# Attention outputs leave the loop undivided: four transposes, a reciprocal and a multiply per group against a division in the next stage, with reciprocals spread through memory

## The chip, the cores and the metric

One NeuronCore of a Trainium2 chip. The metric is the device time of one execution of the whole program in microseconds, the median of several runs. Five engines run in parallel, each through its own instruction list, and wait for each other on semaphores: TensorE (PE; its weight loads are shown as PEld), VectorE (DVE), ScalarE (ACT), GpSimd (POOL) and SyncE (SP), which here only issues DMAs.

## The reference

Four layers on x, 4 x 512 tokens x 512 features. Each adds an attention-like term and a feed-forward term of the normalised x. The change touches the attention of layers 2 and 3, causal softmax attention with 32 heads of 16 features:

```python
scores = einsum("bhsd,bhtd->bhst", q, k) / 4      # after rotary encoding
scores = where(causal, scores, -inf)
out = einsum("bhst,bhtd->bhsd", softmax(scores), v)
y = out.reshape(b, s, 512) @ w_o                  # added to x, with the feed-forward term
```

Layer 2 has 8 key and value heads, each shared by four query heads, and layer 3 has 32. The feed-forward term of layer 2 is a dense product with x, masked by rows; that of layer 3 is a mixture of 16 experts, two per token, and a shared expert.

## The kernel before

The whole network is one program, a sequence of stages, each a block in which the five engines have their own lists. A stage ends only when all its DMAs have landed. Names of tiles carry the stage as a prefix: d_ is the attention of layer 2, g_ that of layer 3, e_ the output stage of layer 2 (here *output stage 2*, `Finish2` and `finish2`), h_ the output stage of layer 3 (*output stage 3*, `Final` and `finish3`). c_ and f_ are scratch arrays in memory.

**`attend`** runs once per layer over 32 groups: 4 batch entries x 8 groups of four heads (NB, NG, GH). Features and scores are arranged with the key position on the partitions, so that scores come as pS[key, query]. ScalarE turns them into PT = exp(pS). The softmax needs the maximum of each query's row; it is found from a second product with the query on the partitions (pX, line 2138), which VectorE reduces under the mask (line 2079). The negated maxima are split into a high and a low part (MN, `split`), transposed on TensorE (`turn_maxima`, pM), copied by ScalarE (MR) and sent by a DMA on ScalarE's queue into the last rows of QS (line 2010), where the score product of the *next* group adds them. The product of the maxima is done two groups ahead. It comes in eleven units (MAXIMA), 0 to 10: four of one head x 512 columns, four of one head x 384, two of two heads x 256, one of four heads x 128. Units alternate between the two halves of pX; `tops` waits at unit u until VectorE has reduced unit u-2 (`top_ready`). Scores come in six units (SCORES) through two halves of pS, released by `exp_ready`.

The values of group n-1 are multiplied in group n (`values`, line 2177). V carries a column of ones, so that pV holds, for head h, 16 feature rows at partition 32h and the row of sums at 32h+16, with the query along the free dimension. ScalarE copies pV to OV (`out_rows`, line 2019), after its third exponential. Then follow `turn_out` (four transposes of OV into pM, line 2188, between units 8 and 9 of the maxima), `normalise` on VectorE (a reciprocal of 128x16 sums, line 2099; a multiply of 128x256, line 2104; between the last maxima and `split`), and a store of AO to o_d by SP (line 1930), 256 bytes in a row. SP's list per group: the value load (waits for the last value product, `pv_done`), two loads of QS and four of KS (wait for the last score unit), the store (waits for `out_ready`). In layer 2 GpSimd zeroes the masked corner of PT (line 2054); in layer 3 TensorE adds a mask product to the scores instead (line 2154). During the last four groups ScalarE's queue loads what the output stage needs first (`following.load`).

**`finish2`** runs over the 4 batch entries. TensorE transposes O (16 transposes, line 2394, through pT and ScalarE's copies to OT), then multiplies XT with W (16 products, 32 passes, line 2400) and OT with WO (32 passes, line 2404) into the same pO; VectorE adds each of four tiles to X (line 2380), and ScalarE's queue stores X, 1 MB. In the last entry VectorE first computes the statistics and the norm for the next stage, whose transposes TensorE does between the tiles. **`finish3`** is alike: a product with the shared expert's H (line 2630), the transposes of O in four units of four per entry, spread between products and partly done for the next entry (line 2611), the turned gates (line 2619), WO (line 2641), and a small bias product (line 2644). VectorE adds the gathered expert rows, eight per entry, before it adds pY.

Of the kernel before, what the change touches and what calls it, by code (L numbers as in the profile page):

```python
# [15 lines left out]
P = 128  # L16
D = 512
# [1841 lines left out]
def attend(nc, tag, nk, entry, o_d, following=None, select=False):  # L1859
# [8 lines left out]
    with ExitStack() as ctx:  # L1868
# [42 lines left out]
        o_psum = sem("o_psum")  # L1911
        rec_ready = sem("rec_ready")
        out_ready = sem("out_ready")
# [13 lines left out]
        o_g = o_d.rearrange("b p t g m -> b g p t m")  # L1927

        def store_o(sp, i, one, g):
            sp.dma_start(o_g[bass.ds(one, 1), bass.ds(g, 1)].rearrange("b g p t m -> (b g p) t m"),  # L1930
                         AO[i][:].rearrange("p t j d -> p t (j d)")).then_inc(o_stored[i], 16)

# [31 lines left out]
        def _(sp):  # L1964
# [3 lines left out]
            def turn(i, r, n):  # L1968
                if from_group(n, 1):
                    last = n - 1  # L1970
                    if isinstance(n, int):
                        G4, G1, one, g = n + NBUF, n + 1, last // NG, last % NG
                    else:
                        G4, G1 = sp.snap(n + NBUF), sp.snap(n + 1)
                        one, g = sp.snap((NBUF * r + i - 1) // NG), sp.snap((NBUF * r + i - 1) % NG)
# [17 lines left out]
            sp.wait_ge(out_ready, NGR)  # L1993
            store_o(sp, (NGR - 1) % 2, (NGR - 1) // NG, (NGR - 1) % NG)
            for i in range(NBUF):
                sp.wait_ge(loaded[i], 16 * NL * (NGR // NBUF))
            for i in range(2):
                sp.wait_ge(o_stored[i], 16 * (NGR // 2))
                sp.wait_ge(v_loaded[i], 16 * (NGR // 2))

        @block.scalar
        def _(act):
# [11 lines left out]
            def out_rows(n):  # L2014

                act.wait_ge(pv_done, n)
                if from_group(n, 2):
                    act.wait_ge(o_psum, n - 1)
                act.activation(OV[:], pV[:], ACT.Copy).then_inc(ov_ready, 1)

            def turn(i, r, n):
                if from_group(n, 2):
                    act.wait_ge(pv_done, n - 1)
                for u, (j, heads) in enumerate(SCORES):
# [6 lines left out]
                    if u == 2 and from_group(n, 1):  # L2031
                        out_rows(n)
                if following and isinstance(n, int) and n >= NGR - 4:
                    for e in range(2):
                        act.wait_ge(o_stored[e], 16 * NG // 2)
# [4 lines left out]
            out_rows(NGR)  # L2040
# [25 lines left out]
        def _(dve):  # L2066
# [28 lines left out]
            def normalise(i, n, stores):  # L2095

                dve.wait_ge(o_psum, n)
                sums = pM[:].rearrange("p (m d) -> p m d", d=2 * HD)
                dve.reciprocal(RC[:], sums[:, :, HD]).then_inc(rec_ready, 1)
                dve.wait_ge(rec_ready, n)  # L2100

                if from_group(n, 3):
                    dve.wait_ge(o_stored[i % 2], 16 * stores)
                dve.tensor_tensor(AO[i % 2][:].rearrange("p t j d -> p (t j) d"), sums[:, :, 0:HD],
                                  RC[:].unsqueeze(2).to_broadcast([P, NT * GH, HD]),
                                  ALU.mult).then_inc(out_ready, 1)
# [15 lines left out]
            normalise(NGR - 1, NGR, (NGR - 1) // 2)  # L2122

        @block.tensor
        def _(pe):
# [54 lines left out]

            def turn_out(n):

                pe.wait_ge(ov_ready, n)
                if from_group(n, 2):
                    pe.wait_ge(out_ready, n - 1)
# [1084 lines left out]
```

## Time and profile before

| | |
|---|---|
| time, median of 3 runs | 2168.38 us (2165.75 to 2168.88) |
| the profiled execution | 2169.09 us, its span 2167.3 us |
| granted TensorE clock, mean | 0.959 |
| busy: PE, DVE, ACT, POOL | 2032.1, 1190.4, 711.9, 419.1 us |
| DMA | 278.92 MB, mean 129 GB/s |
| attention of layer 2 (d_) | 755 to 1084 us, PE 98% busy, DVE 79%, DMA engines 77% |
| output stage 2 (e_) | 1087 to 1213 us, PE 97% busy, DMA engines 36% |
| attention of layer 3 (g_) | 1704 to 2053 us, PE 99% busy, DVE 72%, DMA engines 69% |
| output stage 3 (h_) | 2056 to 2167 us, PE 96% busy, DMA engines 54% |
| issue of one DMA on SP: key load, store of AO | 0.37 and 0.56 us |

Times in the profile are microseconds from the start of the span. Busy time of TensorE is modelled at the ends of instructions, and an instruction's start is the better mark. A label in square brackets at the end of a row says how long the engine was idle before it and what released it.

### The profile page before, as it was taken

What the parts mean: (1) busy time and instruction counts of PE and PEld (TensorE: products, weight loads), DVE (VectorE), ACT (ScalarE), POOL (GpSimd) and SP (SyncE); (2) the same over time, 40 slices, a digit from 0 to 9 for tenths busy, and PEclk for the clock granted to TensorE, in tenths of its full rate; (3) what the DMA queues carried; (4) which work ended last, traced back from release to release, by engine and by line L of the source; (5) the groups of instructions that cost most, each with busy time, mean ns of one, the idle gap of its engine ahead of it and who ended that gap; (6) DMA issues with size and microseconds to landing.
All of it is one profiled execution on the core that took longest, in us unless ns stands there. A gap on an engine that the chain in (4) does not pass through costs nothing. (4 is left out here: it accounts for less than half of the span.)

```text
span 2167.3 us, 30680 instructions
## 1 busy us (share of the span) xinstructions
PE 2032.1 (94%) x9509; PEld 1155.7 (53%) x9510; DVE 1190.4 (55%) x3849; ACT 711.9 (33%) x1202; POOL 419.1 (19%) x611
## 2 busy tenths in 40 slices
PE   7999999899879699999999999995999899999999
PEld 4444444355545356666544444443666577777644
DVE  1446364787757478888601355423333577777432
ACT  1111111254412146666600122210223355555510
POOL 1000000114325212222321122202443100000050
PEclk9999999999989879999999999997999699999999
DMA  7030101112126767887752345379554477777582
GB/s 297 0 121 0 59 21 38 59 48 102 59 90 168 174 97 136 131 137 134 183 219 97 117 151 172 118 238 287 146 145 145 80 129 133 128 135 134 151 278 90
DMA packets 144872, 278.92 MB, mean 129 GB/s; under 512 B 56973, under 2 KB 67349, under 8 KB 131894
## 3 DMA queue, kind: packets, MB, share of 16 engines
q1 hardware_dynamic: 129942, 233.36, 42.6%
q0 software_dynamic: 6560, 21.50, 3.8%
q10 hardware_dynamic: 8272, 22.88, 3.0%
q8 instruction: 47, 0.77, 0.2%
q14 instruction: 51, 0.42, 0.1%
HBM read 188.22 MB, written 85.26 MB: 126 GB/s over the span
## 5 line engine op out<-in xcount | busy, mean ns | idle before, releaser
L2079 DVE CUSTOM_DVE_ANT_0 g_MS<-g_pX,g_MASK 128x256 f32<-128x256 f32 (+3 forms) x512 | 231.1, 489 | 79.5 <-PE g_pX L2138 74.8
L2079 DVE CUSTOM_DVE_ANT_0 d_MS<-d_pX,d_MASK 128x256 f32<-128x256 f32 (+3 forms) x512 | 228.6, 489 | 51.7 <-PE d_pX L2138 43.9
L2027 ACT ACTIVATE g_PT<-g_pS 128x1024 f32<-128x1024 f32 (+1 forms) x192 | 166.0, 882 | 76.3 <-PE g_pS L2154 75.3
L1826 PE MATMUL f_pA<-f_W,f_XT 128*128 128x512 f32 x384 | 175.8, 600 | 5.3 <-PEq L2305 5.3
L2027 ACT ACTIVATE d_PT<-d_pS 128x1024 f32<-128x1024 f32 (+1 forms) x192 | 162.2, 882 | 56.5 <-PE d_pS L2151 56.4
L2138 PE MATMUL d_pX<-d_KS,d_QS 96*128 96x256 f32 (+3 forms) x512 | 158.1, 382 | 16.2 <-DVEq L2071 13.7
L2138 PE MATMUL g_pX<-g_KS,g_QS 96*128 96x256 f32 (+3 forms) x512 | 156.2, 379 | 6.4 <-DVEq L2071 3.7
L2151 PE MATMUL g_pS<-g_QS,g_KS 104*128 104x256 f32 (+3 forms) x512 | 136.2, 345 | 0.5 <-ACT g_PT L2027 0.2
L2138 PEld LDWEIGHTS d_pX<-d_KS,d_QS 96*128 96x128 f32 x512 | 86.2, 199 | 83.4 <-issue 38.4
L2054 POOL TENSOR_SCALAR_AFFINE_SELECT d_PT<-d_PT 128x512 f32<-128x512 f32 x128 | 81.0, 634 | 255.7 <-ACT d_PT L2027 255.7
L2138 PEld LDWEIGHTS g_pX<-g_KS,g_QS 96*128 96x128 f32 x512 | 89.0, 200 | 70.8 <-issue 48.5
L505 PE MATMUL a_pO<-a_MW,a_SG 128*128 128x512 f32 x256 | 119.8, 604 | 0.0
L2151 PE MATMUL d_pS<-d_QS,d_KS 104*128 104x256 f32 (+3 forms) x512 | 116.9, 331 | 2.5 <-DMA d_QS<-d_MR 1.1
L480 PE MATMUL a_pQ<-a_XT,a_WQ 128*128 128x512 f32 x256 | 115.6, 594 | 0.0
L1826 PEld LDWEIGHTS f_pA<-f_W,f_XT 128*128 128x128 f32 x384 | 69.5, 192 | 77.4 <-issue 77.4
L1826 PE MATMUL c_pA<-c_W,c_XT 128*128 128x512 f32 (+1 forms) x256 | 99.7, 530 | 8.0 <-PEq L695 8.0
L2998 PE MATMUL j_pU<-m_W,j_XT 128*128 x392 | 99.7, 399 | 2.6 <-issue 2.6
L412 DVE SCALAR_TENSOR_TENSOR a_XR<-a_pO,a_RD,a_XR 128x512 f32<-128x512 f32 x128 | 92.1, 747 | 12.3 <-PE a_pO L505 8.8
L2998 PEld LDWEIGHTS j_pU<-m_W,j_XT 128*128 128x128 f32 x392 | 72.3, 194 | 44.7 <-issue 36.4
L2151 PEld LDWEIGHTS g_pS<-g_QS,g_KS 104*128 104x128 f32 x512 | 90.0, 196 | 6.7 <-ACT g_PT L2027 2.9
L2154 PE MATMUL g_pS<-g_MB,g_identb 128*128 128x128 f32 (+2 forms) x352 | 91.3, 259 | 0.0
L2151 PEld LDWEIGHTS d_pS<-d_QS,d_KS 104*128 104x128 f32 x512 | 83.9, 194 | 13.0 <-ACT d_PT L2027 4.9
(381 smaller groups left out, 3386.3 us busy)
## 6 DMA issues: line engine op xcount, KB each, us to landing
d_QS<-c_q SPq DMA_DIRECT2D x64, 256.0 KB, 4.4
d_KS<-c_k SPq DMA_DIRECT2D x128, 128.0 KB, 5.7
g_QS<-f_q SPq DMA_DIRECT2D x64, 256.0 KB, 4.4
g_KS<-f_k SPq DMA_DIRECT2D x128, 128.0 KB, 5.6
m_W<-in_w SPq DMA_DIRECT2D x12, 1024.0 KB, 19.3
j_ys<-j_Y SPq DMA_DIRECT2D x48, 256.0 KB, 3.2
f_v<-f_V SPq DMA_DIRECT2D x4, 1088.0 KB, 4.6
g_V<-f_v SPq DMA_DIRECT2D x32, 136.0 KB, 2.1
```

Of the source, the lines that this page charges most:

```text
L412: dve.scalar_tensor_tensor(X[:, t], pO[:, t], RD[:, h % 2, t:t + 1], X[:, t], ALU.mult, ALU.add).then_inc(drained, 1)
L480: ins = pe.matmul(pQ[:, 0], WQ[:, c, h * P:(h + 1) * P], XT[:, c], start=(c == 0), stop=(c == KC - 1))
L505: pe.matmul(pO[:, t], SG[:, h % NSG, t * P:(t + 1) * P], MW[:, h], start=True, stop=True).then_inc(out_psum, 1)
L1826: ins = pe.matmul(pA[:, t % 2, m, 0:width], XT[b % 2][:, c, t * P:(t + 1) * P], W[:, c, at:at + width], start=(c == 0), stop=(c == KC - 1))
L2027: act.activation(PT[i % 2][:, heads[0]:heads[-1] + 1, OFF[j]:OFF[j] + N], scores_of(u), ACT.Exp, scale=SCALE).then_inc(exp_ready, 1)
L2054: pool.affine_select(diagonal, diagonal, [[0, GH], [1, P]], ALU.is_ge, 0.0, base=0, channel_multiplier=-1).then_inc(kept, 1)
L2079: ins = dve.tensor_tensor_reduce(MS[:, u % (2 * GH), e * N:(e + 1) * N], maxima_of(i * TOPS, u)[:, e], MASK[:, S - N:S], 1.0, -BIG, ALU.ad ...
L2138: ins = pe.matmul(out[:, e], QS[i][0:SM - 2 * GH, h, t * P:N], KS[i][0:SM - 2 * GH, h, 0:N], start=(e == 0), stop=(e == len(heads) - 1))
L2151: ins = pe.matmul(out[:, f], KS[i][:, heads[f], j * P:(j + 1) * P], QS[i][:, heads[f], j * P:S], start=(f == e), stop=select and f == e + ...
L2154: ins = pe.matmul(out[:, e:e + together, 0:P], identb[:], MB[:].unsqueeze(1).to_broadcast([P, together, P]), start=False, stop=True)
L2998: ins = pe.matmul(pU[:, i % 2, 0:2 * P], XT[i % 2][:, c], W12[:, bass.ds(e, 1), c].rearrange("p e m -> p (e m)"), start=(c == 0), stop=(c ...
```

## The change

OV, in two buffers, is stored as it is: four DMAs of 16 feature rows and one of the four rows of sums, 2 KB in a row, features on the partitions. `turn_out`, `normalise` and the tiles AO and RC are gone. `turn_maxima` now waits only for the copy of the maxima before. In the output stages O comes in with features on the partitions, so that its transposes and ScalarE's copies to OT go. A new class `Heads` loads the sums of a batch entry (32 heads x 512, as 128x128), takes reciprocals on VectorE, stores them to r_d, loads each of them to the 16 partitions of its head (four loads of 8 heads, RB, 1 MB in all), and VectorE multiplies O by RB in four pieces, whose completion TensorE awaits ahead of the WO products. In `finish2` the reciprocals of an entry stand in VectorE's list behind the additions of the entry before, and ahead of the statistics of the last entry; in `finish3` they are taken an entry ahead. The diff, cut to its core:

```diff
@@ attend @@
-        OV = sb("OV", [P, S])
-        RC = sb("RC", [P, NT * GH])
-        AO = [sb(f"AO{i}", [P, NT, GH, HD]) for i in range(2)]
+        OV = [sb(f"OV{i}", [P, S]) for i in range(2)]
...
+        def store_o(sp, i, G):
+            for h in range(GH):
+                at = 2 * HD * h
+                sp.dma_start(o_g[bass.ds(G, 1), h].rearrange("g d n -> (g d) n"),
+                             OV[i][at:at + HD]).then_inc(o_stored[i], 16)
+            sp.dma_start(s_g[bass.ds(G, 1)].rearrange("g h n -> (g h) n"),
+                         OV[i][HD::2 * HD]).then_inc(o_stored[i], 16)
...
                 if from_group(n, 1):
-                    sp.wait_ge(out_ready, n)
-                    store_o(sp, (i - 1) % 2, one, g)
+                    sp.wait_ge(ov_ready, n)
+                    store_o(sp, (i - 1) % 2, last)
...
-            def out_rows(n):
+            def out_rows(i, n, stores):
                 act.wait_ge(pv_done, n)
-                if from_group(n, 2):
-                    act.wait_ge(o_psum, n - 1)
-                act.activation(OV[:], pV[:], ACT.Copy).then_inc(ov_ready, 1)
+                if from_group(n, 3):
+                    act.wait_ge(o_stored[i % 2], OST * stores)
+                act.activation(OV[i % 2][:], pV[:], ACT.Copy).then_inc(ov_ready, 1)
...
-                if from_group(n, 1):
-                    normalise(i - 1, n, 2 * r + (i - 1) // 2)
-                if more(n, 2):
                     split(n + 2)
...
                 pe.wait_ge(m_split, g + 1)
-                if from_group(g, 3):
-                    pe.wait_ge(out_ready, g - 2)
+                if from_group(g, 1):
+                    pe.wait_ge(m_ready, g)
...
                 beside((8,))
-                if behind:
-                    turn_out(n)
                 beside((9,))
@@ new class Heads @@
+    def load_sums(self, sp, b):
+        if b >= 2:
+            sp.wait_ge(self.r_stored[b % 2], 16 * (b // 2))
+        sp.dma_start(self.SU[b % 2][:], self.s_d[b].rearrange("h (k n) -> (h k) n", n=P)).then_inc(self.s_loaded[b % 2], 16)
+
+    def reciprocals(self, dve, b):
+        dve.wait_ge(self.s_loaded[b % 2], 16 * (b // 2 + 1))
+        dve.reciprocal(self.SU[b % 2][:], self.SU[b % 2][:]).then_inc(self.r_ready, 1)
+
+    def spread(self, sp, b):
+        sp.wait_ge(self.r_ready, b + 1)
+        sp.dma_start(self.r_d[b].rearrange("h (k n) -> (h k) n", n=P), self.SU[b % 2][:]).then_inc(self.r_stored[b % 2], 16)
+        sp.wait_ge(self.r_stored[b % 2], 16 * (b // 2 + 1))
+        if b >= 2:
+            sp.wait_ge(self.scaled, (b - 1) * KC)
+        per = P // HD
+        for c in range(KC):
+            sp.dma_start(self.RB[b % 2][:, c], self.r_d[b, c * per:(c + 1) * per].unsqueeze(1).to_broadcast([per, HD, S])
+                         ).then_inc(self.r_loaded[b % 2], 16)
+
+    def scale(self, dve, b):
+        dve.wait_ge(self.loaded[b % 2], 16 * (b // 2 + 1))
+        dve.wait_ge(self.r_loaded[b % 2], 16 * KC * (b // 2 + 1))
+        for c in range(KC):
+            dve.tensor_tensor(self.O[b % 2][:, c], self.O[b % 2][:, c], self.RB[b % 2][:, c], ALU.mult).then_inc(self.scaled, 1)
@@ finish2 @@
         def _(sp):
+            heads.load_sums(sp, 0)
+            heads.spread(sp, 0)
             front.load_rows(sp, 1)
-            front.load_heads(sp, 1)
+            heads.load(sp, 1)
+            heads.load_sums(sp, 1)
             following.load_weights(sp)
             shared.load_router(sp)
+            heads.spread(sp, 1)
             for b in range(2, NB):
                 sp.wait_ge(y_stored[b % 2], 16)
                 front.load_rows(sp, b)
-                front.load_heads(sp, b)
+                heads.load(sp, b)
+                heads.load_sums(sp, b)
+                heads.spread(sp, b)
...
         def _(dve):
             for b in range(NB):
+                heads.reciprocals(dve, b)
+                heads.scale(dve, b)
                 if b == NB - 1:
                     following.statistics(dve, 0)
...
-                for c in range(KC):
-                    if c >= 2:
-                        pe.wait_ge(ot_ready, b * KC + c - 1)
-                    for t in range(NT):
-                        ins = pe.transpose(pT[:, c % 2, t * P:(t + 1) * P], O[b % 2][:, t, c * P:(c + 1) * P], ident[:])
-                    ins.then_inc(ot_psum, 1)
...
-                pe.wait_ge(ot_ready, b * KC + KC)
+                pe.wait_ge(heads.scaled, b * KC + KC)
@@ finish3 @@
         def _(sp):
+            for b in range(2):
+                heads.load_sums(sp, b)
+            heads.spread(sp, 0)
             for b in range(NB):
                 if b + 1 < NB:
                     if b:
                         sp.wait_ge(y_psum, b * NT)
                         sp.wait_ge(stored[(b + 1) % 2], 16 * NT)
+                        heads.load_sums(sp, b + 1)
                     final.load_rows(sp, b + 1)
+                    heads.spread(sp, b + 1)
...
+            heads.reciprocals(dve, 0)
             for b in range(NB):
                 gates(b)
+                heads.scale(dve, b)
+                if b + 1 < NB:
+                    heads.reciprocals(dve, b + 1)
```

## Rows read from the trace of the kernel before

**Rows 1.** Table of stretches: busy us (count) by engine, TensorE's granted clock, DMA share, GB/s
```profile
774.00:1084.00 310.00, 304.59 (x2272) 192.96 (x2272) 244.83 (x1100) 192.74 (x255) 87.19 (x133) 0.98 0.77 137
```

**Rows 2.** Timeline of one group of the first attention stage: start, us, engine, line, operation
```profile
918.50 0.56 DVE L2079 CUSTOM_DVE_ANT_0 d_MS<-d_pX,d_MASK 128x384 f32<-128x384 f32 x1 [0.28 <-PE d_pX L2138]
...
919.12 0.30 PEld L2138 LDWEIGHTS d_pX<-d_KS,d_QS 96*128 96x128 f32 x2
...
920.02 0.42 DVE L2079 CUSTOM_DVE_ANT_0 d_MS<-d_pX,d_MASK 128x256 f32<-128x256 f32 x1
...
920.50 0.52 PEld L2138 LDWEIGHTS d_pX<-d_KS,d_QS 96*128 96x128 f32 x4
```

**Rows 3.** Timeline of the head of that stage, maxima alone
```profile
762.75 0.42 DVE L2079 CUSTOM_DVE_ANT_0 d_MS<-d_pX,d_MASK 128x256 f32<-128x256 f32 x1
...
763.24 0.93 PEld L2138 LDWEIGHTS d_pX<-d_KS,d_QS 96*128 96x128 f32 x4 [0.55 <-DVE d_MX L2079]
```

**Rows 4.** Timeline of one group of the second attention stage
```profile
1883.10 0.55 DVE L2079 CUSTOM_DVE_ANT_0 g_MS<-g_pX,g_MASK 128x384 f32<-128x384 f32 x1
...
1883.98 0.30 PEld L2138 LDWEIGHTS g_pX<-g_KS,g_QS 96*128 96x128 f32 x2
...
1884.19 0.42 DVE L2079 CUSTOM_DVE_ANT_0 g_MS<-g_pX,g_MASK 128x256 f32<-128x256 f32 x1
...
1884.77 0.65 PEld L2138 LDWEIGHTS g_pX<-g_KS,g_QS 96*128 96x128 f32 x4
```

**Rows 5.** Timeline of the first attention stage: value products' weights, and a late group
```profile
798.06 0.13 PEld L2177 LDWEIGHTS d_pV<-d_PT,d_V 128*17 128x17 f32 x8 [0.36 <-issue]
...
807.47 0.13 PEld L2177 LDWEIGHTS d_pV<-d_PT,d_V 128*17 128x17 f32 x8 [0.37 <-issue]
...
911.55 0.73 PE L2151 MATMUL d_pS<-d_QS,d_KS 104*128 104x512 f32 x2 [0.42 <-DMA d_QS<-d_MR]
...
1056.05 0.13 PEld L2177 LDWEIGHTS d_pV<-d_PT,d_V 128*17 128x17 f32 x8 [0.36 <-issue]
```

**Rows 6.** Timeline of output stage 2: turns, products, statistics and norm of the last batch
```profile
1087.30 3.74 PE L2394 MATMUL e_pT<-e_ident,e_O 128*128 128x128 f32 x16 [3.94 <-PEq L1868]
...
1105.84 13.90 PE L2404 MATMUL e_pO<-e_WO,e_OT 128*128 128x512 f32 x32
...
1119.57 1.04 PE L2394 MATMUL e_pT<-e_ident,e_O 128*128 128x128 f32 x8
...
1122.54 1.88 PE L2400 MATMUL e_pO<-e_W,e_XT 128*128 128x512 f32 x4
...
1181.26 2.47 DVE L1121 BATCH_NORM_STATS2 f_MOM<-f_X 128x6 f32<-128x512 f32 x4
...
1185.48 1.92 DVE L1135 TENSOR_SCALAR f_XN<-f_X,f_MV,f_RS 128x512 f32<-128x512 f32 x4 [1.14 <-POOL f_RS L1116]
```

**Rows 7.** The chain that ended last, output stage 3: start, us, engine, tile, line
```profile
2066.91 3.43 PE h_pY L2641 x8
...
2075.50 0.44 PE h_pT L2611 x4
```

**Rows 8.** DMA issues: queue, count, KB of one, median us from issue to landing
```profile
d_KS<-c_k SPq DMA_DIRECT2D x128, 128.0 KB, 5.7
...
c_o<-d_AO SPq DMA_DIRECT2D x32, 128.0 KB, 5.9
...
out<-h_X SPq DMA_DIRECT2D x16, 256.0 KB, 2.0
e_XT<-c_xt SPq DMA_DIRECT2D x3, 1024.0 KB, 4.8
...
h_X<-x SPq DMA_DIRECT2D x3, 1024.0 KB, 11.9
```

**Rows 9.** VectorE's groups by form: busy us, mean ns of one, idle before
```profile
L379 DVE TENSOR_TENSOR a_SG<-a_RL,a_EX 128x512 f32<-128x512 f32 x32 | 21.9, 684 | 4.8 <-ACT a_EX L322 4.8
...
L2099 DVE RECIPROCAL d_RC<-d_pM 128x16 f32<-128x16 f32 x32 | 8.1, 254 | 15.8 <-PE d_pM L2188 15.8
```

More of the change, by code:

```diff
@@ L2093, in split @@
                 dve.wait_ge(m_split, g + 1)
[L2095 to L2106, printed above, removed]
             def turn(i, r, n):
@@ L2249, in _, with __init__, complete, load @@
             ins.then_inc(pv_done, 1)
-            turn_out(NGR)
+class Heads:
+    def __init__(self, nc, sb, sem, heads_d):
+        self.o_d, self.s_d, self.r_d = heads_d
+        self.O = [sb("O0", [P, KC, S])]
+        self.loaded = [sem("o_loaded_even"), sem("o_loaded_odd")]
+    def complete(self, sb, sem):
+        self.O.append(sb("O1", [P, KC, S]))
+        self.SU = [sb(f"SU{i}", [P, P]) for i in range(2)]
+        self.RB = [sb(f"RB{i}", [P, KC, S]) for i in range(2)]
+        self.s_loaded = [sem("s_loaded_even"), sem("s_loaded_odd")]
+        self.r_ready = sem("r_ready")
+        self.r_stored = [sem("r_stored_even"), sem("r_stored_odd")]
+        self.r_loaded = [sem("r_loaded_even"), sem("r_loaded_odd")]
+        self.scaled = sem("scaled")
+    def load(self, eng, b):
+        eng.dma_start(self.O[b % 2][:], self.o_d[b].rearrange("c p n -> p c n")).then_inc(self.loaded[b % 2], 16)
+    def load_sums(self, sp, b):
[20 more added lines that the diff above has]
+            dve.tensor_tensor(self.O[b % 2][:, c], self.O[b % 2][:, c], self.RB[b % 2][:, c], ALU.mult).then_inc(self.scaled, 1)
@@ L2270, in __init__ @@
         self.XT = [sb("XT0", [P, KC, S])]
-        self.O = [sb("O0", [P, NT, D])]
+        self.heads = Heads(nc, sb, sem, heads_d)
         self.w_in = sem("w_in")
@@ L2286, in load @@
             self.load_rows(eng, 0)
-            self.load_heads(eng, 0)
+            self.heads.load(eng, 0)
     def load_rows(self, sp, b):
@@ L2319, in finish2 @@
         XT.append(sb("XT1", [P, KC, S]))
-        O = front.O
-        O.append(sb("O1", [P, NT, D]))
-        OT = sb("OT", [P, KC, S])
+        heads = front.heads
+        heads.complete(sb, sem)
+        O = heads.O
         pT = ps("pT", [P, 2, S])
         pO = ps("pO", [P, NT, S])
-        w_ready, loaded, o_loaded = front.w_ready, front.loaded, front.o_loaded
-        ot_psum = sem("ot_psum")
-        ot_ready = sem("ot_ready")
+        w_ready, loaded = front.w_ready, front.loaded
         out_psum = sem("out_psum")
@@ L2453, in __init__ @@
         self.H = [sb("H0", [P, 2, S])]
-        self.O = [sb("O0", [P, NT, D])]
+        self.heads = Heads(nc, sb, sem, heads_d)
         self.w_in = sem("w_in")
@@ L2457, in __init__ @@
         self.h_loaded = [sem("h_loaded_even"), sem("h_loaded_odd")]
-        self.o_loaded = [sem("o_loaded_even"), sem("o_loaded_odd")]
     def load_rows(self, sp, b):
-        sp.dma_start(self.O[b % 2][:], self.o_d[b].rearrange("p t g m -> p t (g m)")).then_inc(self.o_loaded[b % 2], 16)
+        self.heads.load(sp, b)
         sp.dma_start(self.H[b % 2][:], self.hs_d[b]).then_inc(self.h_loaded[b % 2], 16)
@@ L2539, in _ @@
             for b in range(NB):
[L2540 to L2544 removed]
+                act.wait_ge(turn_psum, b + 1)
+                act.activation(GTT[:, b % 2], pT[0:GC, b % 2], ACT.Copy).then_inc(gtt_ready, 1)
         @block.gpsimd
```

113 lines of the change are left out of this document (32 added, 81 removed).

## The prediction

> **What bounds the kernel now.** I read four views, in this order. The table of stretches first: in the first attention stage TensorE is busy 305 of 310 us at a granted clock of 0.98 (near its upper level, 2.4 GHz) [rows 1]; the second attention stage (1712 to 2053 us) and the two output stages look alike. So an instruction taken from TensorE looks like time saved. But busy ends are modelled, so the timelines had to say whether TensorE, in such a stretch, runs its next instruction because it is free or because another engine has just let it.
>
> Second, the timeline of one group. The maxima go through two buffers of pX: unit u of a group's eleven can be multiplied once VectorE has reduced unit u-2. Count units from 0: 4 to 7 have 384 columns, 8 and 9 two heads of 256, 10 four heads of 128. In [rows 2] VectorE's reduction of unit 6 starts at 918.50, takes 0.56 and ends at 919.06; TensorE loads weights for unit 8 at 919.12. VectorE's second half of unit 8 ends at 920.02+0.42 = 920.44; TensorE's load for unit 10 is at 920.50. The same 0.06 to 0.07 us stands at the head of the stage, where TensorE has nothing else to do and certainly waits: 762.75+0.42 = 763.17, then 763.24, marked as released by VectorE [rows 3]. So in the first attention stage TensorE enters unit 8 and unit 10 exactly when VectorE permits. The four transposes of the outputs (L2188) stand between these two points in TensorE's program, in time that it would partly spend waiting.
>
> In the second attention stage mask products are added to TensorE's list, and it is later than VectorE: unit 7 is reduced by 1883.10+0.55 = 1883.65, so unit 9 could load at 1883.72, but loads at 1883.98, after the transposes [rows 4]. There 0.26 us is really to be had.
>
> Third, the spacing of groups in the first attention stage, by the value products of each group: 798.06 to 807.47 is 9.41 us, but from 798.06 to 1056.05, 27 groups, the mean is 9.56 [rows 5]. The difference, 257.99 - 27 x 9.41 = 3.9 us, sits ahead of a group's first score product, and the row at 911.55 names its releaser: the DMA that spreads the maxima (MR) into QS.
>
> **The change part by part.** *Attention, TensorE and VectorE.* Per group four transposes, a reciprocal and a multiply go. First stage: between units 8 and 10 TensorE's own work shrinks by the slot of four transposes (0.44 us where nothing stands beside them [rows 7]), but VectorE's chain (data of unit 8, two reductions, 0.07) stays, so unit 10 moves from 920.50 to about 920.51: gain 0. VectorE's saved 0.7 us lies after unit 10, ahead of unit 0, whose successor needs it only 1 us later: 0. Bounds: 0 to 0.44 a group. Second stage: unit 9 moves by 0.26 and everything behind it too; unit 10 may load at 1884.19+0.42+0.07 = 1884.68 and would ask at 1884.77-0.26 = 1884.51 for weights, which are loaded ahead under the mask product, so that this costs nothing. 30 groups have maxima beside them: 30 x 0.26 = 7.8 us (bounds 5 and 13).
>
> *Attention, DMA and queues.* One store of 128 KB per group in pieces of 256 bytes becomes five on SP's queue, in rows of 2 KB: 512 pieces become 68. The old store took a median of 5.9 us to land [rows 8] and is in flight just when the maxima's DMA is; with it gone I expect that DMA to be in time, which gives back the 3.9 us (bounds 0 and 3.9). Four more issues at about 0.45 us each stand behind the key loads and ahead of the value load on SP; SP has that time, as the value load waits for the last value product, which comes 3 us later. ScalarE's copy now waits for the store of two groups before: landed long since. Handing over to the next stage: transposes, reciprocal and multiply (1.5 us) leave the tail, four further issues (1.8 us) enter it: loss 0.3, twice, 0.6 us (bounds +1 and -3).
>
> *Output stage 2.* Removed from TensorE per batch: 16 transposes with their waits for ScalarE's copies, 1119.57 to 1122.54 = 2.97 us [rows 6]. Added: a chain through memory that must end before the WO products. Cover is the XT products, as long as the 32 passes from 1105.84 to 1119.57, 13.73 us. The chain from the end of a batch's products: drain of the last tile 0.9; reciprocal of 128x128, which no row shows (0.25 as for 128x16, or eight times it, 2.0, by elements [rows 9]; I take 1.0, as part of the 0.25 is fixed); SP's issue and the store of 64 KB, 2.5 (a store of 256 KB lands in 2.0 [rows 8]); four broadcast loads, 1 MB in all, also not shown: one load of 1 MB takes 4.8, a key load in a burst of such 5.7, a load of 1 MB beside others 11.9 [rows 8]. With three issues of 0.45 ahead of the last this gives 6.2, 7.1 and 13.3; nearest in form are the key loads, with half the bytes each, so I take 8.1. Four multiplies at 0.68 [rows 9]: 2.7. Sum 15.2 us against 13.7: a new wait of 1.5 us. Batches 1 and 2 gain 2.97-1.5 = 1.5 each. In batch 3 the next stage's statistics and norm stand behind the multiplies on VectorE; they take 1187.40-1181.26 = 6.1 us [rows 6], so they end at 21.3, while TensorE asks for them 3.4 us into the WO products, at 18.7: 2.6 more, net -1.1. Batch 0: sums loaded 2.5, then 1.0, 2.5, 8.1 and 2.7 from 1087.0, ready at 1104.1; the XT products, started at 1087.3 while the granted clock is still low, end near 1104; WO started at 1105.84 before: +1.8. Stage: +3.7 us (bounds -17 and +10).
>
> *Output stage 3.* Removed: 16 turns of O, of which 4 lie ahead of the first WO product; the other 12 are 0.44 us each [rows 7], 5.3 us. First batch: the first multiply ends at 2055.9+2.5+1.0+2.5+8.1+0.7 = 2070.7, where the WO products started at 2066.9 [rows 7]: -3.8. In later batches the reciprocals are asked for a batch ahead, and VectorE's added 3.7 us, plus a wait for the reloaded sums, fit in a batch of 26 us: 0, hidden under TensorE's 56 passes; without that cover each would cost up to 4. Stage: +1.5 (bounds -4 and +5).
>
> Sum: 0 + 7.8 + 3.9 - 0.6 + 3.7 + 1.5 = 16.3 us off the profiled execution's 2169.1, whose span is 2167.3. It stood 0.7 above the median, 2168.4; so the median becomes 2152.
>
> **A rule weighed.** [rows 8] show 4.8 us for 1 MB in one load, and the sum with 6.2 for the four would be 2145. The Trainium skill, "DMA: Bandwidth & Descriptors", section "Rules for kernel authors", says that a DMA is spread over no more engines than divide the outermost dimension of both its sides; eight heads stand outermost in these loads, so by that page they would have half of the sixteen engines. No row of the trace before shows this form; what half the rate would do is a rival below.
>
> **Rivals.** *The whole slot is saved:* the 0.06 us coincidences are chance, and both attention stages shrink by 0.44 x 30 = 13.2 us: 13.2 more in the first, 5.4 more in the second, 2133. For it: TensorE 98% busy; against: the match with [rows 3]. *The spread is quick* (6.2 us): the chains fit under the XT products, 4.9 us more in output stage 2 and 1.9 in stage 3: 2145. *The spread has half the rate:* a store of 256 KB takes 2.0 and a load of 1 MB 4.8 [rows 8], so three quarters of a MB cost 2.8, a whole one 3.7 and 1.1 is fixed; at half the rate four loads take 1.1+7.5+1.4 = 10.0 us, 1.9 more in each of five chains (four batches of stage 2, the head of stage 3), 9.5 us: 2161. For it: the key loads, 128 KB, take longer than the store of 256 KB [rows 8]; against: those stand in a burst. *The spread is late, other side:* the loads of reciprocals run beside the store of x and, in stage 3, beside the gathers of expert rows, and need 13.3 us as the slow row does. Each of the five chains is 5.2 longer and bare: 26 us, time 2178. It turns the sign where the loads pass 8.1+16.3/5 = 11.3 us. For it: [rows 8] has 11.9 for one such load; against: they are issued ahead of the batch's big loads. *No change worth the name:* TensorE gets its time back but the maxima's DMA or SP's longer list holds the groups where they are, and the chains eat the rest: 2164 to 2172.
>
> **How the numbers follow.** Chances: forecast 0.34 (own range 2144 to 2160), whole slot 0.16, quick spread 0.13, half rate 0.14, late spread 0.12, no change 0.11. Such a kernel can be told from no change at about 0.2%, 4.3 us. Faster: 0.34+0.16+0.13 and 0.11 of the half rate's 0.14, 0.74; same: the other 0.03 and 0.11, 0.14; slower 0.12. The range runs from just below the whole slot, 2132, to 2168, and leaves out the late spread and a part of the no-change case.
>
> **What would show it.** Groups of the first attention stage 9.4 us apart, without the waits for MR, and of the second 10.2 instead of 10.5; no L2188; at the head of both output stages, and at each batch of stage 2, TensorE idle ahead of the WO products, released by the multiplies; the last batch of stage 2 with a second idle ahead of the turn of XN. The prediction fails if the groups of the first attention stage fall to 9.0 us, or if a broadcast load lands later than about 10 us after its issue.

## The result: slower by 0.95%

The changed kernel took 2184.57 us (median of 5 runs, 2180.10 to 2191.27), the kernel before, beside it on the same chip, 2165.75 (5 runs, 2160.07 to 2168.88). The ratio is 1.0095, interval [1.0074, 1.0116]: 19 us slower, and outside the range predicted. The profiled execution took 2191.27 us, its span 2189.5 us, with a mean granted clock of 0.949 (before 0.959).

In the first attention stage the table of stretches (as [rows 1]) shows that stage and two stretches inside it:

```profile
774.00:1084.00 310.00, 303.53 (x2131) 180.88 (x2133) 226.53 (x1021) 192.00 (x254) 87.17 (x133) 0.97 0.74 138
820.00:824.00 4.00, 3.75 (x15) 1.61 (x13) 2.08 (x14) 2.15 (x3) 0.82 (x3) 0.57 0.90 182
948.00:952.00 4.00, 4.00 (x20) 1.71 (x20) 1.40 (x4) 2.53 (x3) 0.63 (x1) 0.73 1.03 153
```

TensorE has 141 instructions fewer in the same 310 us. And in the middle of the stage the granted clock falls to its lower level, 1.2 GHz, for some 3 us at a time (0.57 over the 4 us from 820), which it does nowhere between 800 and 1050 us of the trace before. A group's timeline, as [rows 2]:

```profile
896.57 0.55 DVE L2079 CUSTOM_DVE_ANT_0 d_MS<-d_pX,d_MASK 128x384 f32<-128x384 f32 x1
...
897.18 0.30 PEld L2121 LDWEIGHTS d_pX<-d_KS,d_QS 96*128 96x128 f32 x2 [0.18 <-DVE d_MX L2079]
...
897.60 0.42 DVE L2079 CUSTOM_DVE_ANT_0 d_MS<-d_pX,d_MASK 128x256 f32<-128x256 f32 x1
...
898.08 0.52 PEld L2121 LDWEIGHTS d_pX<-d_KS,d_QS 96*128 96x128 f32 x4
```

VectorE's reduction of a 384-column unit ends at 897.12, TensorE loads at 897.18; the second half of unit 8 ends at 898.02, unit 10 is loaded at 898.08: the same 0.06 us as before, now with the wait written beside it. The quiet groups are still 9.40 us apart, as [rows 5] had them.

Output stage 2, VectorE's and TensorE's timelines (as [rows 6]); the multiplies are L2268, the XT products L2410, the WO products L2414:

```profile
1121.98 0.94 DVE L2251 RECIPROCAL e_SU<-e_SU 128x128 f32<-128x128 f32 x1
1136.47 2.50 DVE L2268 TENSOR_TENSOR e_O<-e_O,e_RB 128x512 f32<-128x512 f32 x4 [13.54 <-DMA e_RB<-c_r]
```

```profile
1107.34 14.00 PE L2414 MATMUL e_pO<-e_WO,e_O 128*128 128x512 f32 x32 [1.89 <-DVE e_O L2268]
1121.18 13.90 PE L2410 MATMUL e_pO<-e_W,e_XT 128*128 128x512 f32 x32
1139.02 16.81 PE L2414 MATMUL e_pO<-e_WO,e_O 128*128 128x512 f32 x32 [3.94 <-DVE e_O L2268]
...
1174.22 16.28 PE L2414 MATMUL e_pO<-e_WO,e_O 128*128 128x512 f32 x32 [4.66 <-DVE e_O L2268]
...
1206.56 3.70 PE L2414 MATMUL e_pO<-e_WO,e_O 128*128 128x512 f32 x8 [2.33 <-DVE e_O L2268]
1211.33 1.60 PE L1142 MATMUL e_pT<-f_ident,f_XN 128*128 128x128 f32 x4 [1.07 <-DVE f_XN L1135]
```

TensorE waits 1.89, 3.94, 4.66 and 2.33 us for the multiplies, 12.8 in all. Look at the durations too: behind the two longest waits the same 32 products last 16.8 and 16.3 us instead of 13.9 or 14.0, because they begin at the lower clock. The table of stretches (the last three columns are the granted clock, the DMA share and GB/s) shows it behind the wait of 3.94 us, and full speed behind one of 2.04 us in the kernel with 16 rows, described below:

```profile
1140.00:1144.00 4.00, 4.00 (x6) 1.67 (x5) 0.00 (x0) 0.00 (x0) 2.58 (x3) 0.50 0.56 203
```

```profile
1132.00:1136.00 4.00, 2.18 (x5) 1.06 (x6) 1.76 (x3) 0.00 (x0) 0.00 (x0) 1.00 1.02 398
```

A wait with such products behind it is paid for twice.

The head of output stage 3, SP's timeline and TensorE's (in place of [rows 7]):

```profile
2066.42 0.33 SPq L2255 DMA_DIRECT2D f_r<-h_SU  x1
2070.33 3.44 SPq L2261 DMA_DIRECT2D h_RB<-f_r  x4
```

```profile
2063.76 8.35 PE L2626 MATMUL h_pY<-h_WD,h_H 128*128 128x512 f32 x12 [5.09 <-PEq L1868]
...
2090.93 6.71 PE L2633 MATMUL h_pY<-h_WO,h_O 128*128 128x512 f32 x8 [16.67 <-DVE h_O L2268]
```

The reciprocals leave at 2066.4, the four loads of RB are issued from 2070.3 on, and only at 2090.2, 19.9 us after the first issue, does VectorE multiply. TensorE stands for 16.7 us and then runs its first 8 products in 6.7 us instead of 3.6.

Stage by stage, in us, from the two timelines and those of the experiments below. *Attention* runs from the first score product to TensorE's first instruction of the output stage, so the handover is in it; output stage 2 ends with VectorE's last addition, output stage 3 with the span.

| kernel | ratio to before [interval] | attention 2 | output 2 | attention 3 | output 3 |
|---|---|---|---|---|---|
| before | 1 | 312.3 | 125.8 | 343.8 | 111.3 |
| changed | 1.0095 [1.0074, 1.0116] | 316.9 | 137.1 | 337.3 | 125.7 |
| layer 2 alone | 1.0047 [1.0027, 1.0066] | 316.5 | 133.9 | 338.9 | 111.6 |
| layer 3 alone | 1.0036 [1.0018, 1.0055] | 313.0 | 124.9 | 334.2 | 127.0 |
| gathers held | 1.0064 [1.0041, 1.0086] | 316.4 | 130.5 | 337.6 | 120.7 |
| early | 0.9947 [0.9926, 0.9967] | 317.7 | 113.7 | 342.2 | 105.2 |
| 16 rows | 1.0008 [0.9989, 1.0028] | 314.4 | 122.0 | 333.6 | 117.5 |
| filled | 1.0117 [1.0087, 1.0147] | 315.5 | 134.2 | 342.6 | 122.8 |
| stores behind | 1.0082 [1.0048, 1.0115] | 315.8 | 135.3 | 337.2 | 125.0 |
| early, sooner | 0.9975 [0.9952, 0.9998] | 321.0 | 113.7 | 340.1 | 105.1 |
| 16 rows, held | 0.9985 [0.9969, 1.0001] | 310.1 | 123.1 | 338.7 | 119.0 |
| all together | 0.9939 [0.9917, 0.9961] | 314.0 | 114.1 | 339.5 | 113.4 |
| the same, filled | 0.9928 [0.9906, 0.9950] | 313.6 | 114.0 | 337.9 | 108.5 |
| the same, filled, not held | 0.9937 [0.9919, 0.9955] | 318.8 | 113.7 | 338.3 | 105.3 |

Changed against before: +4.6, +11.3, -6.5, +14.4. The heads of both attention stages vary by up to 6 us between traces, with the granted clock (in layer 3, groups of 12 to 14 us instead of 10.5 among the first three), so one row's attention column is to be read with that much care: the old layer 3 took 343.8 us in the trace before and 338.9 with layer 2 alone. The output columns are what the experiments turn on, but each is one execution, and they vary too. The same output stage 2 took 130.5 to 137.1 us in the five traces that have it (changed, layer 2 alone, gathers held, filled, stores behind), and the same output stage 3 took 122.8 to 127.0 in four; the changed kernel's 137.1 is the longest of its five.

### The profile page after: what moved, and what is told of

It is laid out like the page before. It is cut to its first block and busy times, and to the rows that moved or that the text cites. A ratio compares the mean times of both kernels' runs of the same rounds, so it can differ in the third digit from the quotient of the medians.

```text
span 2189.5 us, 30355 instructions
## 1 busy us (share of the span) xinstructions
PE 2023.1 (92%) x9125; PEld 1122.1 (51%) x9126; DVE 1183.6 (54%) x3761; ACT 692.0 (32%) x1170; POOL 417.7 (19%) x611
```

## The experiments

**Which layer.** One half of the change at a time: in each kernel, one layer's attention, scratch arrays and output stage are those of the kernel before.

```diff
-    front = Finish2(finish_held, nc, x2, scratch2[0], sel, o2, wo2, w2, b2, ident2)
-    attend(nc, "d_", 1, entry, o2, following=front, select=True)
+    front = Finish2_old(finish_held, nc, x2, scratch2[0], sel, o2, wo2, w2, b2, ident2)
+    attend_old(nc, "d_", 1, entry, o2, following=front, select=True)
```

> The change in layer 2 alone; layer 3 is as in the kernel before. Theory (the two traces add up: in layer 2 the attention stage lost 5.0 us through longer waits for MR with the granted clock falling behind them, and output stage 2 lost 11.3 us through bare chains of reciprocals): about 16 us slower than before, 2180 to 2184. Rival 1 (the losses of layer 2 are small and the slower time comes from output stage 3 alone): within 4 us of before. Rival 2 (the sum of the prediction: +3.9 and +3.7 gained, 0.3 lost): 2159, 7 us faster.

> The change in layer 3 alone; layer 2 is as in the kernel before. Theory (attention of layer 3 gains 6.3 us, output stage 3 loses 14.4 us because its first loads of reciprocals stand beside the gathers of expert rows): about 8 us slower than before, 2172 to 2177, and first multiplies of the output stage at least 30 us after the stage's first load. Rival (the prediction's sum, 7.8 gained in attention, 0.3 lost, 1.5 gained): 2157, 9 us faster.

Layer 2 alone was 1.0047, layer 3 alone 1.0036; the two excesses add to 0.83%, against 0.95% for the whole. Both are slower than before, and in the output stages where the two traces said. Layer 2 alone lost less than I had expected, 2174.51 us where 2180 to 2184 stood. The prediction's sum for each layer has the wrong sign; of its parts, the attention of layer 3 has the right one.

**The gathers beside the loads.**

```diff
+                elif b == 0:
+                    pool.wait_ge(heads.r_loaded[0], 16 * KC)
+                    carry_wait(pool, HOLD, NB - 1)
                 for t in range(NT):
```

> The changed kernel; only GpSimd's gathers of expert rows for the first batch entry of output stage 3 are held until the four loads of reciprocals have landed. Theory (the loads, which took 19.9 us from the first issue, are late because the gathers share the DMA engines with them): the loads land within 8 to 12 us of their first issue, TensorE's idle time of 16.7 us ahead of the first WO product falls below 8, and the time falls by 5 to 10 us against the changed kernel, to about 2176; a part is given back if the held gathers are then late for VectorE. Rival 1 (the loads are slow by their own form, or queued behind O, H and X): they still land 17 us or more after issue, and the time rises by the delay of the gathers. Rival 2 (the store of reciprocals and the issues are the main part): gain under 3 us.

VectorE's and TensorE's timelines; the first load was issued at 2063.59:

```profile
2072.87 2.51 DVE L2268 TENSOR_TENSOR h_O<-h_O,h_RB 128x512 f32<-128x512 f32 x4 [10.83 <-DMA h_RB<-f_r]
```

```profile
2073.63 6.38 PE L2636 MATMUL h_pY<-h_WO,h_O 128*128 128x512 f32 x8 [3.69 <-DVE h_O L2268]
...
2097.25 8.22 PE L2629 MATMUL h_pY<-h_WD,h_H 128*128 128x512 f32 x12 [3.49 <-DVE h_X L2609]
```

From issue to multiply 9.3 us instead of 19.9, and TensorE's wait 3.7 instead of 16.7. Three further traces with free gathers and this form of the loads have 17.3 to 18.3 us, so this difference does not come of one execution. Some of it comes back at the second batch entry: the expert rows are now late, 3.5 us and a low clock behind them. The stage gained 5.0 us on the changed kernel's trace, 2.1 to 6.3 on the four traces without the hold; the gain of the whole, 1.0064 for 1.0095, is within the two intervals and not shown by itself.

**The form of the loads.** The same bytes, but 16 rows outermost.

```diff
-    r_d = nc.dram_tensor(tag + "r", (NB, NG * GH, S), F32).ap()
+    r_d = nc.dram_tensor(tag + "r", (NB, NG * GH, 2, S), F32).ap()
...
-        sp.dma_start(self.r_d[b].rearrange("h (k n) -> (h k) n", n=P), self.SU[b % 2][:]).then_inc(self.r_stored[b % 2], 16)
+        for e in range(2):
+            sp.dma_start(self.r_d[b, :, e].rearrange("h (k n) -> h k n", n=P), self.SU[b % 2][:]).then_inc(self.r_stored[b % 2], 16)
...
-            sp.dma_start(self.RB[b % 2][:, c], self.r_d[b, c * per:(c + 1) * per].unsqueeze(1).to_broadcast([per, HD, S])
+            sp.dma_start(self.RB[b % 2][:, c], self.r_d[b, c * per:(c + 1) * per].rearrange("h e n -> (h e) n").unsqueeze(1).to_broadcast([2 * per, HD // 2, S])
```

> The changed kernel with the reciprocals stored twice (one more store of 64 KB per batch entry, so each head has two rows), and each load of reciprocals taking 16 rows, each to 8 partitions, instead of 8 rows, each to 16: same bytes, the outermost dimension 16. Theory (in the last entry of output stage 2 the four loads stand alone, yet show a DMA share of 0.52 and 0.31 with 193 and 121 GB/s and take 8.2 us from the first issue to the multiply: only half of the engines carry them): there the share goes to about 0.8 to 1, and the loads take 6.0 to 6.8 us; with 0.4 to 0.6 us for the second store, each chain of output stage 2 shrinks by 1 to 1.5 us, in all 4 to 6 us off the changed kernel. Rival (the loads' time is issue and latency, or is set by the transfers beside them): share and 8.2 us as before, the time the same or 2 us longer through the second store.

In the last entry of output stage 2 these loads are alone on the DMA engines. The table of stretches shows three microseconds of them, the changed kernel's first and then this one's; the last two columns are the mean busy share of the 16 engines and GB/s (times of packets are summed, so a share can pass 1):

```profile
1198.00:1199.00 1.00, 1.00 (x4) 0.46 (x3) 0.00 (x0) 0.00 (x0) 0.00 (x0) 1.00 0.52 197
1199.00:1200.00 1.00, 1.00 (x4) 0.49 (x3) 0.00 (x0) 0.00 (x0) 0.00 (x0) 1.00 0.54 207
1200.00:1201.00 1.00, 1.00 (x3) 0.38 (x2) 0.00 (x0) 0.00 (x0) 0.00 (x0) 1.00 0.51 176
```

```profile
1184.00:1185.00 1.00, 1.00 (x4) 0.49 (x3) 0.00 (x0) 0.00 (x0) 0.00 (x0) 1.00 0.95 272
1185.00:1186.00 1.00, 1.00 (x3) 0.38 (x2) 0.00 (x0) 0.00 (x0) 0.00 (x0) 1.00 1.06 262
1186.00:1187.00 1.00, 1.00 (x4) 0.45 (x3) 0.00 (x0) 0.00 (x0) 0.00 (x0) 1.00 1.03 246
```

The trace does not name the engines; 0.51 to 0.54 is the share that eight busy engines of sixteen would give, against 0.95 to 1.06 with 16 rows. TensorE's timeline of the stage with 16 rows:

```profile
1104.15 13.90 PE L2415 MATMUL e_pO<-e_WO,e_O 128*128 128x512 f32 x32
...
1133.82 14.00 PE L2415 MATMUL e_pO<-e_WO,e_O 128*128 128x512 f32 x32 [2.04 <-DVE e_O L2269]
...
1162.36 14.00 PE L2415 MATMUL e_pO<-e_WO,e_O 128*128 128x512 f32 x32 [0.81 <-DVE e_O L2269]
...
1190.85 3.70 PE L2415 MATMUL e_pO<-e_WO,e_O 128*128 128x512 f32 x8 [0.76 <-DVE e_O L2269]
```

From first issue to multiply the four loads took 6.6, 7.7, 6.5 and 6.4 us (changed kernel: 11.1, 9.8, 10.6 and 8.2). The waits fall from 12.8 us to 3.6 in all, 9.2 less, and none of them, 2.04 us the longest, is followed by slow products, which saves 2.8 and 2.3 us more, together 14.3 of the stage's 15.1. Against the fastest of the five traces with 8 rows, 130.5, the two traces with 16 rows (122.0 and 123.1) are still over 7 us shorter. I had expected 4 to 6 us off the whole; it was 19, from 1.0095 to 1.0008. The mechanism was right and the size more than three times too small: I had left out the clock, and the head of output stage 3, where these loads went from 19.9 to 11.0 us.

**Both at once.** The two edits together, at the head of output stage 3.

> Loads of reciprocals with 16 rows outermost and the first batch entry's gathers held until the first of these loads have landed, together; each alone is measured. At the head of output stage 3 the four loads took 19.9 us from the first issue to the multiplies in the changed kernel, 11.0 with 16 rows, 9.3 with the gathers held. Theory (two separate causes: half of the engines, and the gathers on the same ones): both together give 6.4 to 7.2 us, as in the batch entries of output stage 2, where nothing stands beside them, and TensorE waits there under 3 us instead of 9.2; the stage is 5 us shorter than with 16 rows alone if the held gathers don't come late, about the same if they do (3.5 us in the run with held gathers). Rival (one cause, measured twice): 9 us or more, as the better of the two.

From issue to multiply 8.6 us, not 6.4 to 7.2. The four cases are 19.9 (neither), 11.0 (16 rows), 9.3 (held) and 8.6 (both): the two causes overlap, and what keeps it 1 to 2 us above the loads of output stage 2 (6.3 to 7.3 in this trace) is open. TensorE waited 6.2 us, more than with held gathers alone, for the first load is issued 6.8 us into the stage (4.2 there): the first store of reciprocals took 2.5 us for 1.6, and the second landed 1.6 us behind it. The stage, 119.0, gained nothing over 16 rows alone.

**The chain ahead of the stage.** Sums of three entries are loaded in the last four groups of attention, and their reciprocals stand behind VectorE's last maxima.

```diff
             for n in range(NGR):
                 turn(n % NBUF, n // NBUF, n)
+            following.heads.reciprocals(dve, 0)
...
+                if isinstance(n, int) and n == NGR - 2:
+                    following.heads.store(sp, 0)
+                if isinstance(n, int) and n == NGR - 1:
+                    following.heads.spread(sp, 0)
```

> The changed kernel with the chain through memory moved ahead: the sums of three batch entries are loaded during the last four groups of attention, their reciprocals (one instruction of 128x384) stand behind VectorE's last maxima, SP stores them and loads those of entry 0 ahead of the last group's store; entry 3's are taken in the output stage two entries ahead of need. Theory (the losses of the output stages are these chains, bare, and the lower clock behind them): TensorE no longer waits for the multiplies by more than about 2 us per entry; output stage 2 takes 113 to 118 us (137.1 changed, 125.8 before), output stage 3 106 to 109 (125.7 and 111.3), in all 2142 to 2150, faster than before by 16 to 24. Rival 1 (the multiplies and the extra MB per entry cost by themselves): output stages as before or longer, 2160 to 2170. Rival 2 (the loads beside the last groups delay the attention's own DMAs): the last four groups lengthen by more than 3 us.

```profile
1132.70 13.90 PE L2432 MATMUL e_pO<-e_WO,e_O 128*128 128x512 f32 x32
1146.43 13.90 PE L2428 MATMUL e_pO<-e_W,e_XT 128*128 128x512 f32 x32
1160.17 13.90 PE L2432 MATMUL e_pO<-e_WO,e_O 128*128 128x512 f32 x32
```

TensorE's timeline has no wait left in output stage 2, and the stages take 113.7 and 105.2 us, 12.1 and 6.1 less than before the change: what the 16 removed transposes per entry were worth. But the handovers from the last score product took 13.5 and 11.8 us instead of 8.8 and 7.8. Whole: 2151.94 us, 0.53% faster than before, some 11.5 us where I had expected 16 to 24. These loads have still 8 rows outermost: off the path, their rate doesn't matter.

**The loads sooner still.** Loads of RB one group earlier, the rows of entry 0 too, WO behind them.

> The kernel with the early chain, whose handover from the last score product to the first product of the output stage took 13.5 and 11.8 us where the changed kernel has 8.8 and 7.8, because the loads of reciprocals are issued ahead of the last group's stores. Here these loads are issued one group sooner, directly behind the store of the reciprocals, and the rows of entry 0 (3 MB in layer 2) are loaded one group sooner too, with WO behind them. Theory (the handover waits for the last stores, which share the engines with these loads): both handovers fall to 8 to 10 us, 5 to 7 us off the early kernel's 2152: 2144 to 2148. Rival (the last stores are late anyway): 2150 to 2154. A loss is possible where the sooner loads hold up the maxima of the last group.

```profile
1073.33 2.08 PE L2138 MATMUL d_pS<-d_QS,d_KS 104*128 104x512 f32 x4 [5.42 <-DMA d_QS<-d_MR]
```

The handovers did fall, to 8.2 and 7.8 us, but 3 MB of rows now stood ahead of the last group's maxima on the DMA engines: TensorE waited 5.4 us for MR, and the attention stage of layer 2 took 321.0 us for 317.7, though its handover was 5.3 shorter. That was the loss named as possible. The whole, 0.9975 for 0.9947, is not told apart from the early kernel's: the intervals overlap, and the two traces last 2148.9 and 2149.2 us. That the rows held MR up is read from the order of the issues and that one wait, and was not tested by itself.

**Why the first attention stage has falls of the clock.** Two theories: TensorE has less to do (put work back), or the new stores delay MR (move them behind it).

```diff
+            def turn_out(n):
+                pe.wait_ge(ov_ready, n)
+                pe.wait_ge(m_ready, min(n + 2, NGR) if isinstance(n, int) else n + 2)
+                for t in range(NT):
+                    pe.transpose(pM[:, t * P:(t + 1) * P], ident[:], ident[:])
```

> The changed kernel with four transposes per group put back on TensorE between units 8 and 9 in both attention stages, of a constant into pM, which nothing reads: TensorE has the old work, everything else is new. The attention stage of layer 2 took 308.1, 307.7 and 307.6 us in three traces with the new stores (304.2 in the fourth) and 303.2 and 303.9 with the old ones; one to four stretches at half clock stand inside the new ones and none inside the old. Theory A (TensorE, relieved of work, idles more, and the granted clock falls): the stage takes 303 to 304 us again with no fall inside it, and the attention stage of layer 3, 329 us, goes back to 333 to 337, which shows how much the transposes cost there; time within 4 us of the changed kernel's. Theory B (the new stores delay MR, and those waits bring the fall): still one or more falls, waits for MR as in the changed kernel, 307 to 309 us.

```diff
                     sp.wait_ge(ov_ready, n)
+                    if more(n, 1):
+                        sp.wait_ge(m_loaded[(i + 1) % 2], 16 * (2 * r + (i + 1) // 2 + 1))
```

> The changed kernel; in both attention stages SP issues the five stores of a group only when the transfer of the next group's maxima (MR) has landed; before, they go out together. Theory B (the stores share the DMA engines with MR's transfer, which makes score products late and lets the clock fall): TensorE's waits for MR in the attention stage of layer 2 go from 2.8 us in 8 waits to under 0.5, no fall of the clock inside it, 303 to 304 us instead of 308; about 4 us off the changed kernel. Theory A (TensorE's own idle time): waits and falls stay, 307 to 309. A third way: the stores now reach into the key and value loads of the next group, and the waits move there.

With the stores behind MR, waits for it and a fall stay (TensorE's waits in that stage: us in total, times, longest; then a stretch of the stage in the filled kernel, at full clock throughout):

```profile
PE d_pS L2136 <- DMA d_QS<-d_MR: 1.3, 4, 0.6
```

```profile
800.00:1050.00 250.00, 247.78 (x1872) 157.60 (x1872) 195.85 (x885) 156.43 (x209) 66.27 (x104) 1.00 0.77 134
```

I took the spacing of VectorE's split, once a group, for the 23 to 27 groups from 795 to 1050 us in all fourteen traces. The two old forms: means 9.56 and 9.50 us, no group with a fall. Nine with the removal and no filler (the early and the sooner kernel among them): means 9.52 to 9.59 apart from 11 groups of 11.2 to 13.0 us, none to three a trace, each with the clock at its lower level (and one of 13.1 us in the kernel with sooner loads, where TensorE waited 1.55 us for ScalarE, whose queue had just issued loads of the output stage). Three with filler (the expectation of the run behind this counts one more trace of full lists than there was): no such group, but means of 9.62, 9.66 and 9.72. So the stores are not the cause, and what was taken from TensorE's list is what allows the falls; the filler brings back the transposes and also their waits, for OV and MR, and the runs don't separate these two. The falls cost 2.2 us each in the mean, 1.2 times a stage, and the filler costs about as much, 0.1 us a group. Ahead of ten of the eleven falls TensorE had waited 0.25 to 0.68 us for MR, and ahead of one, in the kernel with held gathers, for nothing over 0.15 us; before, a wait of 0.42 [rows 5] led to none, nor did waits of 0.62 and 0.64 with filler. One expectation failed: with filler the stage of layer 2 as a whole, handover apart, took 306.7 us and not 303 to 304; the filler's own 0.1 us a group is a part of that, and the first three groups were 1.3 us longer than before. The filled kernel also measures the transposes in the second attention stage: groups of 10.49 us before, 10.26 (each fourth 10.4) without them, 10.48 with the filler.

**Together.** Early sums, 16 rows, the first loads of RB as the first instructions of each output stage; with held gathers, then with filler in layer 2, then with free gathers.

> What the runs point to, in one kernel: sums of three entries loaded and their reciprocals taken and stored during the last groups of attention, 16 rows outermost in the loads of reciprocals, the first of these loads issued as the first thing of each output stage (not ahead of the last stores of attention, where they lengthened the handover by 4 us), the first gathers of output stage 3 held until they have landed. Theory: handovers 8.8 and 7.8 us, output stage 2 at 113 to 115 us, output stage 3 at 105 to 109; 7 to 9 us less than the early kernel, about 2143 to 2148, faster than before by 0.8% to 1.0%. Rival (the first loads are late for the multiplies again, or the held gathers for VectorE): 2150 to 2156, no better than the early kernel.

> The kernel of the run before with one thing more: in the attention stage of layer 2 alone, four transposes of a constant per group, which nothing reads, stand where the removed ones stood. In four traces with TensorE's full list (two of the old form, one with such filler) the granted clock never fell inside that stage, in seven without it there were one to four falls of about 2 us each. Theory (the idle time that the removal opens lets the clock fall, the filler costs nothing there because VectorE sets the pace): no group of that stage past the first three above 10.3 us, and 1 to 4 us less than without the filler. Rival (falls are chance; four transposes cost TensorE's time as they do in layer 3, 0.2 us a group): 6 us more.

> The kernel of the run before (early sums, 16 rows, first loads of reciprocals as the first thing of each output stage, filler in the attention of layer 2) with the gathers of output stage 3 no longer held. The held gathers made TensorE wait 2.98 us (with filler) and 5.66 us (without) for VectorE's expert rows ahead of the second batch entry, with the granted clock falling behind. Theory: unheld, the loads of reciprocals take about 11 us beside the gathers (as with 16 rows and free gathers), which leaves TensorE 1 to 3 us of waiting ahead of the first WO product, and nothing ahead of the second entry; output stage 3 takes 105 to 108 us instead of 108.5, the whole 2143 to 2148. Rival (the gathers push the loads out again, as in the changed kernel): the first multiply 14 us or more into the stage, 2150 or more.

The handovers are back at 8.8 to 9.9 us in layer 2 and 7.8 in layer 3. Held gathers come late here too (TensorE waits 5.66 and 2.98 us for expert rows, stage 113.4 and 108.5); free, the loads take 8.6 us, and TensorE's timeline shows no wait ahead of the first WO product:

```profile
2045.45 1.88 PE L2652 MATMUL h_pY<-h_WD,h_H 128*128 128x512 f32 x4
2047.17 3.60 PE L2659 MATMUL h_pY<-h_WO,h_O 128*128 128x512 f32 x8
```

The medians are 2153.16, 2149.00 and 2148.03 us. All three beat both kernels, by 0.6 to 0.7% against before; none can be told from the early kernel (0.9947), so the expected 0.8 to 1.0% was too much. The filler's own effect is not shown by these runs.

## Why the prediction was wrong, step by step

- *First attention stage, 0 for TensorE's freed slot:* right. Units 8 and 10 still start 0.06 us behind VectorE, quiet groups are 9.40 us apart. What "0" left out is that the freed time has a price: falls of the clock, some 2.7 us a stage.
- *3.9 us from relieved waits for MR:* wrong in its cause. One row was taken for all of it: between 798 and 1056 us of the trace before TensorE waits for MR twice, 0.42 and 0.35 us, 0.8 in all, and where the other 3.1 us come from is open (an engine's modelled ends can hide short waits). Nor was the old store shown to delay MR: mean spacing apart from falls is as before, with the stores moved behind too. This step and the falls make the stage +4.6 where -3.9 stood.
- *Second attention stage, +7.8:* right, a little large: 0.23 us a group, 0.1 less in each fourth, make 6.0 us; the traces have 6.5 with the handover.
- *Handovers, -0.6:* 8.8 us for 9.2, and 7.8 for 8.1, so 0.6 gained and not lost; the bounds held.
- *Output stage 2, +3.7:* the failed step. For entry 1, by its own terms: reciprocal 0.94 (1.0 taken), store 3.7 (2.5), loads 9.8 (8.1), multiplies 2.5 (2.7); with the drain the chain lasted 17.8 us under 13.9 of cover, so 3.9 of waiting, not 1.5. The second idle time of the last entry, ahead of the turn of XN, came as forecast, but as 1.07 us for 2.6. The unknown term was not bounded wrongly (6.2 to 13.3), but taken from the key loads, whose form is another. Its cause is the rival that I gave 0.14: the four loads went at half the busy share. The Trainium skill, "DMA: Bandwidth & Descriptors", "Rules for kernel authors", puts it as a limit by the outermost dimension: one of size under 16 confines the whole DMA to at most that many engines. The busy share here, 0.52 with 8 rows and 1.03 with 16, agrees. I had priced that rival at 10.0 us for the loads, which is nearly what entry 1 took, and at 9.5 us in all, because I counted only the longer transfer. What no case had was the second payment: in entries 1 and 2 the products behind waits of 3.94 and 4.66 us ran at the lower clock, 2.9 and 2.3 us more. Measured: 11.3 us lost where 3.7 gained stood.
- *Output stage 3, +1.5:* the other failed step, 14.4 us lost where 1.5 gained stood, by the mechanism of the late spread (0.12): the loads beside the gathers, 19.9 us, beyond the 13.3 that I took for its price. *Other entries 0:* nearly; in layer 3 alone one entry waited 2.7 us.
- *Where the two rivals went wrong:* I treated half rate and lateness as alternatives. They act together, and chains that lie bare by 2 to 5 us in output stage 2 and by 16.7 at the head of output stage 3 turned the sign.

## What to carry to other kernels

Before a transfer is put on the critical path, look at its outermost dimension and at what else is in flight at that moment; the same bytes took 6.4, 8.2 or 19.9 us here. A wait of TensorE is to be counted with the slow products that may stand behind it: in the output stages of these traces every wait of 3.5 us or more for another engine had them, seven of the nine from 2.6 to 3.3 had, and those from 1.2 to 2.3 had not. Length alone does not settle it, though: the wait of 1.07 us for XN, a few us behind another wait, had them in four of five traces. Work that is late at a stage's head and known earlier (sums of finished batch entries) belongs into the stage before; whether its DMAs stand ahead of that stage's last urgent ones or behind moved 4 to 5 us between the handover and the stages, and no order of the three tried is told from the others in the whole.

## What the hardware showed that I had not expected

Doubling the busy share of these loads did not double their rate: 176 to 207 GB/s at a share of 0.51 to 0.54, 246 to 272 at 0.95 to 1.06. A reciprocal of 128x128 took 0.945 us and one of 128x384 2.55, so about 6.3 ns per element of a partition and little fixed cost, where the prediction took part of 0.25 us as fixed. And TensorE's clock can fall in a stage in which it is 98% busy by the profile (303.5 of 310 us), after a wait of 0.25 us, once four transposes in a group of 9.4 us were taken from its list.
